# Context sums of linear attention: one product of 512 columns for two of 256, halves added on DVE

**Profile.** The page is one execution under the profiler, slowest core; times in us unless marked ns, Lnnn a source line. Parts: engine busy times, 40 slices in busy tenths (PEclk is TensorE's granted clock), DMA queues, the critical chain, the costliest instruction groups (busy, mean ns, idle before and its releaser), DMA issues.

```text
span 2440.5 us, 49989 instructions
## 1 busy us (share of the span) xinstructions
PE 2392.4 (98%) x15308; PEld 2076.0 (85%) x15308; DVE 1889.0 (77%) x4439; ACT 1502.4 (62%) x4776; POOL 1032.9 (42%) x835
## 2 busy tenths in 40 slices
PE   7999999999999999999999999999999999999996
PEld 5798888989889888888988889888898888988886
DVE  6687778787787887877877778777878778788777
ACT  4574856748467483764838557485674846748374
POOL 5361543615336162451624526154361533616331
PEclk9999999999999999999999999999999999999998
DMA  5021121221212211131202212112122121221100
GB/s 206 31 96 42 61 82 70 96 78 36 70 70 96 78 44 62 70 104 70 78 27 88 87 70 93 43 60 84 70 96 78 37 70 70 96 78 42 64 36 35
DMA packets 51333, 174.70 MB, mean 72 GB/s; under 512 B 5024, under 2 KB 5152, under 8 KB 47008
## 3 DMA queue, kind: packets, MB, share of 16 engines
q1 hardware_dynamic: 51104, 171.65, 20.1%
HBM read 138.08 MB, written 33.55 MB: 70 GB/s over the span
## 4 chain that ended last, share of the span: by engine, by line
PE 55%; issue 21%; POOL 17%; ACT 4%; DVE 2%; POOLq 1%; DMA 0%; ACTq 0%; SPq 0%; DVEq 0%
PE bank L403 10%; PE bank L405 10%; PE bank L404 10%; POOL e_buf L1131 8%; PE bank L414 7%; PE bank L425 7%; PE bank L447 3%; POOL c_part L1116 3%; POOL c_part L1081 3%; POOL yr L1136 3%; PE bank L569 2%; PE bank L495 2%; ACT e_buf L809 2%; PE bank L628 1%; ACT c_part L869 1%
## 5 line engine op out<-in xcount | busy, mean ns | idle before, releaser
L881 ACT ACTIVATE e_buf<-bank,qmin 128x64 f32<-128x64 f32 x1024 | 310.5, 325 | 146.9 <-DVE e_buf L1452 145.7
L1131 POOL TENSOR_TENSOR e_buf<-e_buf,qrden 128x512 f32<-128x512 f32 x256 | 268.1, 1050 | 226.9 <-DVE qrden L1467 221.2
L403 PE MATMUL bank<-m_part,t_part 128*128 128x256 f32 x1024 | 311.3, 304 | 4.6 <-DVE t_part L1476 2.3
L403 PE MATMUL bank<-ct_part,t_part 128*128 128x256 f32 x1024 | 307.8, 301 | 1.2
L404 PE MATMUL bank<-ct_part,t_part 128*128 128x256 f32 x1024 | 289.0, 282 | 0.0
L405 PE MATMUL bank<-ct_part,t_part 128*128 128x256 f32 x1024 | 288.9, 282 | 0.0
L404 PE MATMUL bank<-m_part,t_part 128*128 128x256 f32 x1024 | 288.9, 282 | 0.0
L405 PE MATMUL bank<-m_part,t_part 128*128 128x256 f32 x1024 | 288.6, 282 | 0.0
L1325 DVE TENSOR_TENSOR t_part<-bank,t_part 128x512 fp32r<-128x512 f32 x256 | 173.7, 689 | 126.8 <-ACT t_part L820 124.7
L820 ACT ACTIVATE t_part<-bank 128x512 fp32r<-128x512 f32 x256 | 149.7, 598 | 167.6 <-PE bank L405 140.0
L1126 POOL TENSOR_TENSOR rstd<-ve,minus_half 128x2 f32<-128x2 f32 x47 | 32.4, 690 | 516.7 <-DVE ve L1366 514.0
(11 more groups left out here) (171 smaller groups left out, 7092.4 us busy)
## 6 DMA issues: line engine op xcount, KB each, us to landing
xt_buf<-in_xt SPq DMA_DIRECT2D x64, 512.0 KB, 6.1
xa<-in_x SPq DMA_DIRECT2D x64, 512.0 KB, 4.8
raw<-in_ctxt SPq DMA_DIRECT2D x64, 512.0 KB, 3.6
raw<-in_ctx SPq DMA_DIRECT2D x62, 512.0 KB, 4.7
out<-x SPq DMA_DIRECT2D x31, 1024.0 KB, 3.9
x<-in_ctx SPq DMA_DIRECT2D x2, 512.0 KB, 7.3
x<-in_bt SPq DMA_DIRECT2D x1, 1024.0 KB, 8.0
out<-x SPq DMA_DIRECT2D x2, 512.0 KB, 3.1
```

Of the source, the lines that this page charges most:

```text
L403: mm(dst, stat(HI), mov(HI), start=first, stop=False)
L881: one = activation(e_buf[:, o + h * LD:o + (h + 1) * LD], bank("q", s)[:, h * LD:(h + 1) * LD], ACT.Exp, bias=qmin[:, s % 2, h:h + 1], sca ...
L1131: tt(v, v, qrden[:, n % 2, :].unsqueeze(2).to_broadcast([P, LH, LD]), ALU.mult).then_inc(q_norm, 1)
```

**Timings so far.**

| what | value |
|---|---|
| time, median of 3 | 2440.58 us |
| time of the profiled execution | 2442.27 us |
| its span | 2440.5 us |
| TensorE (PE) busy | 2392.4 us, 98% |
| weight loads (PEld) busy | 2076.0 us, 85% |
| VectorE (DVE) busy | 1889.0 us, 77% |
| ScalarE (ACT) busy | 1502.4 us, 62% |
| GpSimd (POOL) busy | 1032.9 us, 42% |
| granted clock of TensorE, mean | 0.995 |

**Reference program.**

```python
kh = jnp.einsum('bcn,oc->bon', k, Wk).reshape(b, HEADS, DIM_HEAD, -1)
vh = jnp.einsum('bcn,oc->bon', v, Wv).reshape(b, HEADS, DIM_HEAD, -1)
qh = jax.nn.softmax(qh, axis=-2) * SCALE
kh = jax.nn.softmax(kh, axis=-1)          # over the 2048 columns
context = jnp.einsum('bhdn,bhen->bhde', kh, vh)
out = jnp.einsum('bhde,bhdn->bhen', context, qh)
out = jnp.einsum('bcn,oc->bon', out, Wo) + bo
```

**Patch.** The product of the high part of the exponentials takes the high and the low part of c side by side, 512 columns, into the whole bank; the product of the low part by c's high part goes on top of the first 256. ScalarE scales the first half into gs, and a new step of DVE, `g_add`, adds the scaled second half and frees the bank. It is put at four places in DVE's list. The turn of gs for head 2 moves behind the first query product.

```diff
                 for n in range(4):
-                    last = three(bank("g", h)[:, 0:T], lambda p: t_part[:, c % 2, p, n * P:(n + 1) * P],
-                                 lambda p: ct_part[:, 4 * c + n, p, :], c == 0 and n == 0, c == 3 and n == 3)
+                    k = 4 * c + n
+                    mm(bank("g", h)[:, :], t_part[:, c % 2, HI, n * P:(n + 1) * P],
+                       ct_part[:, k, :, :].rearrange("p s t -> p (s t)"), start=k == 0, stop=k == NT_ - 1,
+                       skip_group_check=True)
+                    last = mm(bank("g", h)[:, 0:T], t_part[:, c % 2, LO, n * P:(n + 1) * P], ct_part[:, k, HI, :],
+                              start=False, stop=k == NT_ - 1, skip_group_check=True)
...
                 context(i, 3, 0, (3, 2))
-                mt(i, 2, 0)
...
                 q_product(i, 0)
+                mt(i, 2, 0)
                 context(i, 3, 1, (3, 3))
...
-                activation(gs[:], bank("g", h)[:, 0:T], ACT.Copy,
-                           scale=krden[:]).then_inc(bank_free[bank_of("g", h)], 1)
+                activation(gs[:], bank("g", h)[:, 0:T], ACT.Copy, scale=krden[:]).then_inc(gs_half, 1)
...
+            def g_add(i, h):
+                dve.wait_ge(gs_half, i * H + h + 1)
+                v.scalar_tensor_tensor(gs[:], bank("g", h)[:, T:2 * T], krden[:], gs[:], ALU.mult,
+                                       ALU.add).then_inc(bank_free[bank_of("g", h)], 1)
...
                 xd_make(i, 2)
                 if not ffn:
                     out_scales()
+                g_add(i, 0)
                 key_min(i, 1, 0)
...
                     ar_sums()
+                g_add(i, 1)
                 residual(i, 2)
...
                 x1_apply(2, [1])
+                g_add(i, 2)
                 et_lo_parts(i, 3, 1)
...
                 q_min_sub(i, 1)
+                g_add(i, 3)
                 m_add(i, 2)
```

More of the change, by code:

```diff
@@ L224, in build @@
         kden_step, krden_ready = sem("kden_step"), sem("krden_ready")
-        et_hi, g_chunk = sem("et_hi"), sem("g_chunk")
+        et_hi, g_chunk, gs_half = sem("et_hi"), sem("g_chunk"), sem("gs_half")
         m_hi, m_lo = sem("m_hi"), sem("m_lo")
```

**Effect.** New time over old: 1.0336, so slower.

The changed kernel took 2523.98 us (median of 5 runs, 2521.11 to 2525.42) against 2440.7 us before: a ratio of 1.0336, 95% interval 1.0323 to 1.0349. That is 83 us more, 34 us more than the forecast of 49 us and above its range.

A forecast was written before the change was run, and what follows sets the result against it. TensorE, busy for 98% of the span, was taken to bound the kernel. The terms -8 (wider products) + 46 (head 0) + 8 (head 3) + 3 (head 2's turn) gave +49 us: 2491 us, range 2478 to 2504 us.

The forecast's parts named there:

- The pause at head 0: Head 0's addition on DVE, behind gates, mask and xd: TensorE stands still about 3.1 us in 15 batches, 46 us.
- What a pause costs: TensorE's wait at head 0: any new wait lengthens the run; charged as 3.1 us of standstill in each of 15 batches.
- Head 3: Turn of gs for head 3: the addition puts some 0.5 us behind the scaled copy, 16 times, 8 us.
- The wider product saves 6 to 10 us: TensorE's product groups: 0.35 us in place of 0.36 us, 1,024 groups at 0.006 to 0.01 us each.
- Moving the turn of head 2: Turn of head 2, put behind the first query product: exposes its own time, some 0.2 us a batch, 3 us.

**Why the prediction was wrong.**

The main cause of the measured 83 us: DVE's list. The addition that completes gs for head 0 stands behind the gates, the mask and xd, so TensorE, which bounds the kernel, pauses there for 3.2 us in each of 15 batches and 5.3 us in the first, and the pause lowers its granted clock from 1.00 to 0.50 behind it in 10 of the 16. With that one addition moved up into the gates, and nothing else, the kernel took 2465.9 us in place of 2524.0; and with the pause left but filled with products that are thrown away it took 2507.2 us, with the clock at 1.00 behind the pause in every batch.

- *The pause at head 0: 3.1 us in 15 batches, 46 us.* Right: the distance to the turn grew by 3.2 us a batch. The first batch was put at nothing because it has no gates, but the split of wq, 2.9 us, stands in DVE's list in their place, ahead of the mask and xd: it waited 5.3 us.
- *What a pause costs.* This is the step that failed: the sum charged the pause with its length alone. The clock fell to half in 10 of 16 batches, and the products behind started 0.42 us apart and not 0.23. Filling the pause with products of no use gave back 17 us.
- *Head 3: 0.5 us in 16 batches, 8 us.* Right for the turn: 0.55 us a batch, and undoing it for head 3, in the kernel whose addition for head 0 was moved up, gave 8.7 us. Put at nothing was a second wait some 3 us later, for the masked context cx, 0.6 us in each of 14 batches, 8 us. It has two parts: the addition makes DVE's last operation ahead of its loop's jump end 0.48 us later, and the jump itself takes 0.46 us in place of 0.17. With 16 tiny operations put into DVE's list of the kernel before and nothing else, the jump took 0.46 us as well, but cx came only 0.12 us late and the kernel took 2441.5 us, as before.
- *The wider product saves 6 to 10 us.* Right in sign, too large: in the kernel before, with nothing else changed, the wider products gave 3.5 us. The 6 ns a group are there (0.352 against 0.358 us), and part of them is waited away where a chunk starts.
- *Moving the turn of head 2: 3 us.* The stretch from the turn of head 1 to the last product ahead of the turn of head 3 took 35.84 us, against 35.62 with the wide product alone: 0.2 us a batch, as expected, with the addition of head 2 in it.

The starts of TensorE's matmuls, added up over all 16 batches, place the 83 us: 54 ahead of the turn of head 0 (3.2 in each of 15 batches and 5.5 in the first), 16 behind it, where the clock is low, 9 ahead of the turn of head 3, 8 at the wait for cx, and -4 in all other stretches. The forecast had 46, 0, 8, 0 and -5, in all 49. So the missing 34 us are 16 of the clock, 8 of cx, 8 at head 0, of which 5.5 are the first batch, and 2 of smaller differences.

**What to carry to other kernels.**

When a step moves to another engine, its price is the place it gets in that engine's list, not its 0.48 us: read what stands ahead of it there, and when the reader wants the result. Charge a pause of a TensorE that was never idle with its length and with the clock behind it, and look at the granted clock of that stretch, as the busy share doesn't show it. Price the intended gain by the distance between starts over many groups first: here it was 6 ns a group, and 3.5 us or 0.14% of the run in the end, less than one badly placed wait of half a microsecond a batch.

**What the runs showed of the hardware.**

- A pause of 3.2 us (5.3 in the first batch) in otherwise unbroken work brought TensorE's clock to its lower level in 10 of 16 batches, and in 15 of 16 in a kernel whose head 3 was put back to three products without an addition. So a change that removes a real wait can measure as nothing as long as such a pause remains: that kernel took 2527.6 us against 2524.0, and the same edit in the kernel without the pause gave 8.7 us.
- Eleven products of no use ahead of the turn, which shorten the wait but not the time until the turn can start, made the kernel 17 us faster: the clock behind the pause then stayed at 1.00.
- A product of 512 columns of these operands starts its successor after 0.235 us, one of 256 after 0.117 to 0.120: widening saves about 6 ns for each pair and its weight load.
- The jump back of DVE's loop took 0.17 us, from the branch to the next instruction, while the queue of instruction loads moved 86 packets in the run, and 0.46 us with 157, after 16 tiny operations were added to the loop. In two other kernels with 157 packets it took 0.83 us, which stays open. It cost time here only as far as TensorE was waiting for the first operation behind the jump.
